# A three-layer interaction kernel: one merged store, two transfers for the other factor, a halved first load, and PE kept busy before tile 0

**Profile.** The page is one execution under the profiler, slowest core; times in us unless marked ns, Lnnn a source line. Parts: engine busy times, 40 slices in busy tenths (PEclk is TensorE's granted clock), DMA queues, the critical chain, the costliest instruction groups (busy, mean ns, idle before and its releaser), DMA issues.

```text
span 640.4 us, 7593 instructions
## 1 busy us (share of the span) xinstructions
PE 597.6 (93%) x2004; PEld 377.0 (59%) x2004; DVE 552.5 (86%) x498; ACT 348.0 (54%) x433; POOL 518.6 (81%) x340
## 2 busy tenths in 40 slices
PE   0069899999999999999999999999999999999998
PEld 0046566666656666666666666666666666666553
DVE  1379979999999999999999999999999999999550
ACT  3254636565564747466555747465655647465322
POOL 5678999989898998989899998989898956748250
PEclk9989999999999999999999999999999999999999
DMA  9678181644628091735637190825537180902000
GB/s 224 183 265 320 23 316 48 244 131 153 219 72 299 16 337 21 271 101 176 197 108 263 35 337 3 298 74 203 170 141 230 62 307 0 327 17 71 1 0 0
DMA packets 74957, 100.25 MB, mean 157 GB/s; under 512 B 16033, under 2 KB 30369, under 8 KB 74946
## 3 DMA queue, kind: packets, MB, share of 16 engines
q1 hardware_dynamic: 65248, 94.18, 42.8%
q10 hardware_dynamic: 4578, 4.66, 2.7%
q0 software_dynamic: 5120, 1.29, 1.7%
HBM read 94.10 MB, written 6.00 MB: 156 GB/s over the span
## 4 chain that ended last, share of the span: by engine, by line
PE 87%; POOL 8%; issue 2%; DMA 2%; SPq 1%; ACT 0%; POOLq 0%
PE acc L623 38%; PE acc L632 30%; PE acc L637 15%; POOL gathered L313 5%; POOL plain L322 3%; PE split L692 1%; DMA gathered<-tables,rows_now 1%; DMA x_scratch<-gathered 1%; PE split L647 1%; DMA ids_sb<-ids 0%; PE acc L647 0%; SPq L249 0%; PE xk_ps L647 0%; PE split L643 0%; PE xk_ps L697 0%
## 5 line engine op out<-in xcount | busy, mean ns | idle before, releaser
L322 POOL TENSOR_TENSOR plain<-x_pairs,xk_sb 128x1024 f32<-128x1024 f32 x144 | 341.0, 2393 | 44.2 <-ACT xk_sb L428 43.2
L423 ACT CAST prod_hi<-split 128x1024 fp32r<-128x1024 f32 x224 | 223.7, 1014 | 200.8 <-DVE split L536 197.6
L536 DVE TENSOR_TENSOR split<-x_pairs,xk_ps 128x1024 f32<-128x1024 f32 x224 | 273.3, 1227 | 34.6 <-DMA x_pairs<-x_scratch 8.0
L623 PE MATMUL acc<-plain,w_plain 128*128 128x512 f32 x608 | 286.3, 595 | 3.0 <-POOL plain L322 3.0
L545 DVE TENSOR_TENSOR prod_lo<-split,prod_hi 128x1024 fp32r<-128x1024 f32 x224 | 272.3, 1219 | 14.0 <-ACT prod_hi L423 14.0
L632 PE MATMUL acc<-prod_hi,w_lo 128*128 128x512 f32 x448 | 236.4, 528 | 37.6 <-ACT prod_hi L423 37.6
L313 POOL DMA_INDIRECT gathered<-tables,rows_now x160 | 154.0, 962 | 47.1 <-issue 32.7
L632 PE MATMUL acc<-prod_hi,w_hi 128*128 128x512 f32 x448 | 177.1, 395 | 0.0
L623 PEld LDWEIGHTS acc<-plain,w_plain 128*128 128x128 f32 x608 | 115.1, 190 | 93.0 <-issue 76.2
L637 PE MATMUL acc<-prod_lo,w_hi 128*128 128x512 f32 x448 | 140.5, 395 | 0.0
L632 PEld LDWEIGHTS acc<-prod_hi,w_lo 128*128 128x128 f32 x448 | 85.3, 190 | 85.8 <-issue 72.0
(11 more groups left out here) (31 smaller groups left out, 49.0 us busy)
## 6 DMA issues: line engine op xcount, KB each, us to landing
x_pairs<-x_scratch SPq DMA_DIRECT2D x80, 1024.0 KB, 7.2
x_scratch<-gathered SPq DMA_DIRECT2D x64, 72.0 KB
gathered<-tables,rows_now POOLq DMA_INDIRECT x160
x_other<-x_scratch SPq DMA_DIRECT2D x32, 80.0 KB
x_other<-x_scratch SPq DMA_DIRECT2D x16, 96.0 KB
x_scratch<-gathered SPq DMA_DIRECT2D x64, 6.0 KB
wt_sb<-wt ACTq DMA_DIRECT2D x2, 512.0 KB, 4.5
x_scratch<-gathered SPq DMA_DIRECT2D x16, 54.0 KB
```

What stands on the lines that cost most here:

```text
L322: nc.gpsimd.tensor_tensor(plain[:, plain_buffer(g), 0:k, :], x0_pairs[:, parity, c:c + k, :], over_chunks(xk[:, parity, :], k), ALU.mult). ...
L423: nc.scalar.copy(prod_hi[:, buf, 0:k, :], split[:, psum_buffer(g), 0:k, :]).then_inc(hi_ready, 1)
L536: nc.vector.tensor_tensor(split[:, psum_buffer(g), 0:k, :], x0_pairs[:, parity, c:c + k, :], over_chunks(xk_ps[parity][:, :], k), ALU.mult ...
L623: last = nc.tensor.matmul(out, w_plain[layer][:, g, j, :], plain[:, slot, j, :], start=start, stop=False)
```

**Old kernel.**

| what | us |
|---|---|
| time, median of 3 | 642.78 |
| profiled execution | 642.25 |
| its span | 640.4 |
| PE busy | 597.6 (93%) |
| DVE busy | 552.5 (86%) |
| POOL busy | 518.6 (81%) |
| ACT busy | 348.0 (54%) |

**Task.**

```
e  = stack([tbl_f[ids[:, f]] for f in 39 fields], axis=1)   # 512 x 39 x 16
x0 = xk = e
for W, b in three layers of 128 outputs:
    z  = relu(einsum('bhd,bkd,hks->bsd', x0, xk, W) + b)
    # layers 0, 1: z[:, :64] is the next xk, z[:, 64:] goes to the output; layer 2: all of z
logit = sum over d of everything that goes to the output     # 512 x 256
h = relu(concat([logit, dense_ctx]) @ W_top1 + b_top1)       # 512
h = relu(h @ W_top2 + b_top2)                                # 256
y = h @ W_top3
```

**Change tried.** The eight or nine transfers of a tile's store become two, each with the source read five times; the other factor comes in two transfers, not three, in sections of 43 partitions (the weights on the host follow). The first quad of tile 0 is loaded as two pairs of chunks with a semaphore of its own for the first pair. In tile 0 the ReLU of layer 0 is written to PSUM (for DVE) first and then to SBUF (for POOL), where it was SBUF first and a copy to PSUM. PE runs 22 products of no use (256 columns, into the other accumulator) once the store of tile 0 has landed, and 12 more between layer 0 and layer 1 of tile 0. POOL's ten gathers in the latter part of tile 0 are placed three after the multiply of layer 0, one after each of the next four multiplies, and three at the end, where eight came after the multiply of layer 0.

```diff
-SECTIONS = (0, 48, 88, P)
+SECTION = 43
-LAST_GP = 96
-X0_ROWS = FIELDS * (COPIES - 1) + LAST_GP * GJ_FULL // TB
+X0_ROWS = FIELDS * COPIES
-FIRST_GATHERS_AFTER = [(0, 0)] * PL[1] + [(0, 8), (8, 8), (8, 9), (9, 9), (9, GJ), (GJ, GJ)]
+FIRST_GATHERS_AFTER = [(0, 0)] * PL[1] + [(0, 3), (3, 4), (4, 5), (5, 6), (6, 7), (7, GJ)]
+FIRST_IDLE, SECOND_IDLE = 22, 12
...
             def load_other(t, parity):
-                for i, (first, end) in enumerate(zip(SECTIONS, SECTIONS[1:])):
-                    sp.dma_start(x0_other[first:end, parity, :], ...)
+                whole = P // SECTION
+                sp.dma_start(x0_other[0:whole * SECTION, parity, :],
+                             bass.AP(tensor=a.tensor, offset=a.offset,
+                                     ap=[[(SECTION + 1) * N, whole], [N, SECTION], [1, N]])
+                             ).then_inc(other_in[parity], 16)
+                sp.dma_start(x0_other[whole * SECTION:P, parity, :], ...)
...
             def store(t, odd, half):
-                for copy in range(COPIES):
-                    ...
-                for copy in range(COPIES - 1):
-                    ...
+                for parts, columns, first in ((P, slice(0, m), 0), (REST_GP, slice(m, m + DIM), FIELDS_FULL * N)):
+                    n = columns.stop - columns.start
+                    sp.dma_start(bass.AP(tensor=a.tensor, offset=a.offset + first,
+                                         ap=[[n, parts], [FIELDS * N, COPIES], [1, n]]),
+                                 gathered[0:parts, odd, columns].rearrange("p (o n) -> p o n", o=1)
+                                 .to_broadcast([parts, COPIES, n])).then_inc(x0_stored[odd], 16)
...
             load_other(0, 0)
-            for q in range(QUADS):
+            load_chunks(0, 0, 0, WIDE, first_pair_in)
+            load_chunks(0, 0, WIDE, QUAD - WIDE, quad_in[0][0])
+            for q in range(1, QUADS):
                 load_quad(0, 0, q)
...
-                if layer == 1:
+                psum_first = layer == 1 or (isinstance(t, int) and t == 0)
+                if psum_first:
                     relu(xk_ps[parity][lower, :], z[feeding, :], layer, feeding)
-                    relu(xk_ps[parity][upper, :], z[feeding, :], layer, feeding).then_inc(xk_in_psum[2], 1)
+                    relu(xk_ps[parity][upper, :], z[feeding, :], layer, feeding).then_inc(xk_in_psum[layer + 1], 1)
                 relu(xk_sb[lower, parity, :], z[feeding, :], layer, feeding)
                 relu(xk_sb[upper, parity, :], z[feeding, :], layer, feeding).then_inc(xk_in_sbuf[layer + 1], 1)
-                if layer == 0:
+                if not psum_first:
                     act.wait_ge(xk_in_sbuf[1], t + 1)
                     nc.scalar.copy(xk_ps[parity][:, :], xk_sb[:, parity, :]).then_inc(xk_in_psum[1], 1)
...
+            def idle_products(count):
+                for _ in range(count):
+                    nc.tensor.matmul(acc[1][:, :], w_hi[0][:, 0, 0, :],
+                                     w_hi[0][:, 0:WIDE].rearrange("p i j s -> p (i j s)"), start=True, stop=True)
+
             pe.wait_ge(w_split, 3)
+            pe.wait_ge(x0_stored[0], STORED_INC)
+            idle_products(FIRST_IDLE)
             contract(0, 0, S[0], -S[0], PL[0], -PL[0], 0)
+            idle_products(SECOND_IDLE)
```

More of the change, by code:

```diff
@@ L55 @@
 REST_GP = (FIELDS - FIELDS_FULL) * TB
-LAST_GP = 96
-X0_ROWS = FIELDS * (COPIES - 1) + LAST_GP * GJ_FULL // TB
-assert FIELDS_FULL * TB == GJ_FULL * P and REST_GP <= P and LAST_GP * GJ_FULL % TB == 0
+X0_ROWS = FIELDS * COPIES
+assert FIELDS_FULL * TB == GJ_FULL * P and REST_GP <= P
 assert X0_ROWS >= P + max(QUAD_ROW) + STEP * (QUAD - 1)
@@ L93 @@
 FIRST_GATHERS = GJ - PL[1]
-FIRST_GATHERS_AFTER = [(0, 0)] * PL[1] + [(0, 8), (8, 8), (8, 9), (9, 9), (9, GJ), (GJ, GJ)]
+FIRST_GATHERS_AFTER = [(0, 0)] * PL[1] + [(0, 3), (3, 4), (4, 5), (5, 6), (6, 7), (7, GJ)]
 assert len(GATHERS_AFTER) == len(FIRST_GATHERS_AFTER) == P_TILE
+FIRST_IDLE, SECOND_IDLE = 22, 12
+assert WIDE * WIDE * LAYER == N and S[0] >= WIDE
 H1, H2 = 512, 256
@@ L167, in build @@
         other_in = [sem(f"other_in{parity}") for parity in range(2)]
+        first_pair_in = sem("first_pair_in")
         quad_in = [[sem(f"quad_in{parity}{q}") for q in range(QUADS)] for parity in range(2)]
@@ L219, in plain_buffer @@
             return (PL[0] + g) % PLAIN_RING
-        OTHER_INC = 16 * (len(SECTIONS) - 1)
+        OTHER_INC = 32
         QUAD_INC = 16
-        STORED_INC = 16 * (2 * COPIES - 1)
+        STORED_INC = 32
         block = ctx.enter_context(nc.Block())
@@ L235, in load_other @@
                 a = x0_dram[t, 0]
-                for i, (first, end) in enumerate(zip(SECTIONS, SECTIONS[1:])):
[L237 to L240, removed]
+                whole = P // SECTION
[3 more added lines that the diff above has]
+                             ).then_inc(other_in[parity], 16)
+                sp.dma_start(x0_other[whole * SECTION:P, parity, :],
+                             bass.AP(tensor=a.tensor, offset=a.offset + whole * (SECTION + 1) * N,
+                                     ap=[[N, P - whole * SECTION], [1, N]])
+                             ).then_inc(other_in[parity], 16)
             def store(t, odd, half):
@@ L246, in store, with load_chunks @@
                 m = GJ_FULL * DIM
-                for copy in range(COPIES):
-                    parts = P if copy < COPIES - 1 else LAST_GP
-                    sp.dma_start(bass.AP(tensor=a.tensor, offset=a.offset + copy * FIELDS * N, ap=[[m, parts], [1, m]]),
-                                 gathered[0:parts, odd, 0:m]).then_inc(x0_stored[odd], 16)
-                for copy in range(COPIES - 1):
-                    sp.dma_start(bass.AP(tensor=a.tensor, offset=a.offset + (copy * FIELDS + FIELDS_FULL) * N,
-                                         ap=[[DIM, REST_GP], [1, DIM]]),
-                                 gathered[0:REST_GP, odd, m:m + DIM]).then_inc(x0_stored[odd], 16)
-            def load_quad(t, parity, q):
[L258 to L263, removed]
+                for parts, columns, first in ((P, slice(0, m), 0), (REST_GP, slice(m, m + DIM), FIELDS_FULL * N)):
[4 more added lines that the diff above has]
+                                 .to_broadcast([parts, COPIES, n])).then_inc(x0_stored[odd], 16)
+            def load_chunks(t, parity, c, k, loaded):
+                a = x0_dram[t, 0]
+                sp.dma_start(x0_pairs[:, parity, c:c + k, :],
+                             bass.AP(tensor=a.tensor, offset=a.offset + (QUAD_ROW[c // QUAD] + STEP * (c % QUAD)) * N,
+                                     ap=[[N, P], [STEP * N, k], [1, N]])
+                             ).then_inc(loaded, 16)
+            def load_quad(t, parity, q):
+                load_chunks(t, parity, QUAD * q, QUAD, quad_in[parity][q])
             store(0, 0, 0)
@@ L559, in _ @@
             for i in range(S[0]):
-                dve.wait_ge(quad_in[0][of_kind("s", 0)[i][0] // QUAD], QUAD_INC)
+                c, k = of_kind("s", 0)[i]
+                if c + k <= WIDE:
+                    dve.wait_ge(first_pair_in, 16)
+                else:
+                    dve.wait_ge(quad_in[0][c // QUAD], QUAD_INC)
                 multiply(0, i, S[0], i - S[0], 0)
@@ L706 @@
     ins = {k: np.asarray(v) for k, v in inputs.items()}
-    part, section = np.arange(P), np.searchsorted(SECTIONS, np.arange(P), "right") - 1
+    part, section = np.arange(P), np.arange(P) // SECTION
     field = (part + STEP * np.arange(CHUNKS)[:, None]) % FIELDS
```

**Forecast.** PE, busy from 100 to 600 us, bounds the kernel, so only an earlier start counts. PE alone gains near 9 us, but waiting for POOL leaves 5 (POOL's 2.6 plus about 2.5 slack): 637.7 us, range 634.9 to 640.3.

**After the run.** The edit cost 0.51% of the run time.

The kernel after takes 646.91 us (median of 12 runs, 644.54 to 649.16); the kernel before took 642.89 us in the same comparison. The ratio is 1.0051, 95% interval 1.0038 to 1.0064. It is not the quotient of the two medians, which lie 4.02 us (0.6%) apart. The forecast was 637.7 us, some 5 us less than before. The profiled execution took 649.16 us with a span of 646.1, the longest of the twelve.

What follows compares the result with a forecast made beforehand.

Steps and rivals of the forecast that it cites:

- one issue fewer: Loads of tile 0: one issue fewer for the other factor saves 0.4 us.
- The store and the first pair: Start of tile 0: two store issues save 1.7 us; loading half the first quad takes some 1.4 us less.
- The start of DVE: Tile 0: DVE starts about 3.5 us earlier, at 27.2.
- The order of the ReLU: Layer 1 of tile 0: evacuation to PSUM first takes another 0.7 us off DVE's start.
- POOL's start: Layer 1 of tile 0: POOL's start, 43.23 before, hangs on its own chain and moves only about 2.6 us earlier.
- The gathers: Tile 0: spreading the gathers removes the 2.59 us in which PE waited for POOL at 71.83.
- The clock: From 44.5 to 60 us: idle products lift PE's clock from 0.81, which costs about 3 us of PE time.
- The slack: Turn of tile 1: PE had about 2.5 us of slack behind POOL, itself 2.6 us earlier; 5 us in all.
- The gains listed for PE: Up to tile 1: 3.5 + 0.7 + 3 + 2.6, near 9 us for PE alone, part becoming a wait for POOL.
- The strongest way to the other side: Layer 0 of tile 0: 22 idle products outlast the first pair, POOL lags further, giving 644 us; slower had chance 0.02.

**Why the prediction was wrong.**

**The main cause: the new transfer of the other factor ran on two of the sixteen DMA engines.** The kernel was to become 5 us faster and became 0.5% slower. The change loads the factor of layer 0 as one transfer of two sections of 43 partitions and one of 42 partitions, instead of 48, 40 and 40. The prediction booked this as one issue fewer, 0.4 us saved. In fact the factor of tile 0, issued at 22.02 us, was there at 30.00; before it was issued at 23.58 and there at 26.57. Everything queued behind it on the two engines came late too: of the sixteen increments by which the semaphore of quad 1 (the second megabyte of pairs) tells that its parts have landed, fourteen came by 33.22 and the last two at 35.47 and 35.64. POOL waits for quad 1; its first product of tile 1 started 3.92 us late (87.32 against 83.40), partly by the wait described under gathers, and from about 130 us on the products of DVE ran 3.97 to 4.01 us late. With the three old transfers alone put back into the kernel after, it took 643.12 us, 0.9991 of the kernel before, where the changed kernel stood at 1.0051; with the two new transfers alone put into the kernel before, it took 647.46 us, 1.0062 of it. That is 3.9 us one way and 4.0 the other. This turned the result to the slower side. It is about half of the distance between forecast and result: with the transfer put right the kernel gained about 0.6 us, which cannot be told from nothing, where 5 were forecast, for the reasons under gathers, clock and slack below.

The Trainium skill, page "DMA: Bandwidth & Descriptors", section "Why a DMA increments its semaphore by 16 and not by 1", says that a transfer is spread over the largest number of engines up to 16 that divides the slowest dimension of both its sides, and that the issuing sequencer writes the missing increments itself at once. This trace agrees: the transfer with an outer dimension of 2 gives 2 increments, the one of 42 partitions gives 14, and with one write by the sequencer for each that is the 18 that were seen, of which four came only from 29.35 us on (the two of the first transfer, and two of the second that by this reading are on the same two engines); before, 48, 40 and 40 partitions give 16, 10 and 10 and two such writes, the 38 that were seen.

**The store and the first pair.** That the store would be shorter and the loads would start about 1.7 us earlier was right (22.02 against 23.58): from the first issue of the store to the first load it was 5.21 us with nine transfers and 3.27 with two. The start of DVE was to be 3.5 us earlier; it was 0.6 us later, for the reason above. With the old three transfers it was 4.2 us earlier (26.48 against 30.69), so this term was right for what it covered.

**The order of the ReLU.** Writing the ReLU of layer 0 to PSUM first was to save 0.7 us of DVE's start in layer 1. From ACT's first ReLU to DVE's first product it was 2.04 us before (40.09 to 42.13) and 1.35 after (41.91 to 43.26), so this term was right. POOL, whose copy came later, did not wait for it: its first product of layer 1 followed its first one of layer 0 by 9.50 us, as before (9.49).

**POOL's start.** Its first product was to be 2.6 us earlier and was 2.05 later; with the three transfers back it was 2.2 earlier. That POOL hangs on quad 1 and on its own gathers was seen, the late transfer was not. (The prediction does not work out the 2.6; its own terms for the earlier loads, 1.7 and 0.4, make 2.1.)

**The gathers.** The prediction took the spread gathers of tile 0 as a gain of 2.59 us, the wait of PE for POOL in layer 2. It did not ask what POOL would then wait for. With three gathers ahead of its first product of layer 2 instead of eight, POOL is ready before ACT has written the ReLU of layer 1: it idled 1.97 us in the changed kernel and 3.12 us when the gathers alone were spread in the kernel before, which took 645.61 us, ratio 1.0034. The gathers that had filled this time stood later, ahead of tile 1's first product. PE's wait of 2.59 us did go, but in its place PE waited for POOL three times between 82 and 95 us, for 1.54, 1.28 and 1.01 us. This placement is harmful by itself, but with the three transfers back it cost nothing that could be told: 0.9991 with spread gathers, 0.9987 with the old ones.

**The clock.** The 3 us that the lowered clock of PE (0.81 from 44.5 to 60 us) was said to cost were not on the path. The idle products did lift it to 1.00, yet DVE's products in layer 1 of tile 0 and layer 0 of tile 1 follow each other at the same distance: the sixth of the kernel starts at 45.76 us and the twelfth at 60.55 before, 47.50 and 62.29 after, 14.79 us in both, and 14.78 to 14.79 in the six other kernels that were run. PE, faster now, waited more (busy for 13.80 of 15.5 us instead of 15.46). DVE paces this stretch, not PE. Layer 0 of tile 0 did not get the faster clock: the 22 products ended at 29.44 us, PE then waited 4.18 us for the late data, and its matmuls took 0.63 us each until about 39.9 us. They took 0.63 us in the kernel without the idle products too, and 0.39 us from the start when the three old transfers were back and layer 0 began at 29.33 us, right behind the idle products. Without any idle product the changed kernel took 647.00 us, 1.0042, as slow within the intervals.

**The slack.** The prediction added 2.5 us of slack, which PE was said to have behind POOL at the turn of tile 1, to POOL's 2.6 us, and let the kernel gain both. This step failed too: already in the kernel before, PE waited 0.38 us for POOL at 83.51 us. The traces of seven kernels (the changed one, with the transfers, the gathers or both put back, without the idle products, and the kernel before with either edit alone) show in its place that the steady stretch, from about 130 us on, is shifted by the larger of POOL's and PE's shift at tile 1, within 0.12 us. This fits POOL and PE both being full there: to gain, both must come early. This is also why the start that was 4.2 us earlier for DVE with the three transfers back came to so little: PE was 4.8 us ahead at tile 1, but POOL had been 2.2 us ahead, idled 1.18 us for the ReLU, and 1.1 us were left. (The gains listed for PE, 3.5, 0.7, 3 and 2.6, add up to 9.8 and not to "near 9"; nothing hangs on it.)

The strongest way to the other side was named as idle products that outlast the first pair. In the changed kernel they ended at 29.44, before the data, and were not the cause. With the three transfers back they did reach into layer 0, which began at 29.33 us, 0.57 us after its first data were rounded (28.76), but PE then waited 0.50 us for DVE at its next step, so nothing was lost by it.

**What stays open.** The two harmful edits cost 4.0 us (the transfers) and 2.2 us (the gathers) when each is put alone into the kernel before, but only 4.1 us together: the changed kernel stands at 1.0051, and at 0.9987 with both undone. The larger-of-two rule tells this in kind, not to the last microsecond, since the executions of one kernel spread over up to 4.6 us.

The end of the kernel is not explained either. In the profiled executions of three kernels (the changed one, the one without the idle products, and the kernel before with the spread gathers alone) the granted clock was 0.79 from 628 to 636 us and eight matmuls of the top network took 5.38 us; in the other five it was 1.00 and they took 3.68 us. All three have the spread gathers and POOL 3.7 us or more late. Why the clock fell there, and in how many of the executions that were not profiled, is not known. The changed kernel with the gathers put back took 645.51 us, ratio 1.0030, 1.4 us less than the changed kernel; as the steady stretch moved by only 0.09 us between the two profiled executions, the difference may lie in this end.

**What to carry to other kernels.**

Before merging transfers, look at the outermost dimension of both sides of the new one, and afterwards count how many increments its semaphore receives and when: a small outer dimension, here 2, put the bytes on a few DMA engines, and all that was queued behind them waited. Before moving fill-in work out of an engine's way, find the next thing that this engine waits for; work that stood in a wait was free. Before pricing a lowered clock, look whether PE is what the stretch waits for. Where two engines are both full from some point on, a faster start counts only as far as the later of the two comes earlier.

**What the runs showed of the hardware that was not expected.**

- A transfer of 172 KB with an outer dimension of 2 was issued at 22.02 us and had landed only at 29.35 to 29.92; the three old transfers, 256 KB together, had landed 2.90 us after the first issue (23.58 to 26.48) in the kernel before.
- The late transfer also held up the engine that issues the loads: the six issues of the pairs took 8.18 us behind the two-engine transfer and 4.90 us behind the old three, all else equal.
- A wait of PE of 3.85 us ended at 70.81 us, and the granted clock was 0.72 from 70 to 76 us, and four matmuls took 3.04 us instead of 1.98 (the changed kernel with both edits undone); after a wait of 2.59 us in the kernel before the clock stayed at 1.00 over the same stretch.
- A granted clock of 1.00 in the rows does not always mean fast matmuls: from 33 to 41 us the changed kernel without the idle products shows 1.00 and the one with them 0.57, but matmuls of 512 columns took 0.63 us in both until about 39.8 us, and about 0.4 us afterwards.
